# Rows turned by TensorE against rows turned by VectorE in 32x32 blocks behind a quadrant copy, in a fused cross-attention and channel-mix kernel

**Profiler page.** The page is one execution under the profiler, slowest core; times in us unless marked ns, Lnnn a source line. Parts: engine busy times, 40 slices in busy tenths (PEclk is TensorE's granted clock), DMA queues, the critical chain, the costliest instruction groups (busy, mean ns, idle before and its releaser), DMA issues. The chain is left out here.

```text
span 1833.4 us, 24430 instructions
## 1 busy us (share of the span) xinstructions
PE 1786.5 (97%) x9232; PEld 1429.9 (78%) x9232; DVE 1347.3 (73%) x2067; ACT 1092.3 (60%) x1611; POOL 783.6 (43%) x608
## 2 busy tenths in 40 slices
PE   7789999999999999999999999989999999999999
PEld 6567777777777777777777777767788888888887
DVE  5677777777777777777777777677788778778855
ACT  5376676666766666766767667655545445444542
POOL 4254544445455455444454454542323233233332
PEclk9899999999999999999999999999999999999999
DMA  9600111311201311011032011221111211211201
GB/s 316 211 24 18 53 36 40 94 45 41 70 18 52 92 30 64 29 47 64 31 86 70 18 52 47 75 87 69 47 47 62 76 47 46 92 47 46 69 24 46
DMA packets 84229, 115.82 MB, mean 63 GB/s; under 512 B 24080, under 2 KB 32656, under 8 KB 84112
## 3 DMA queue, kind: packets, MB, share of 16 engines
q1 hardware_dynamic: 78464, 105.87, 17.7%
q10 hardware_dynamic: 5648, 8.39, 1.2%
HBM read 72.30 MB, written 41.94 MB: 62 GB/s over the span
## 5 line engine op out<-in xcount | busy, mean ns | idle before, releaser
L794 POOL TENSOR_TENSOR e_l<-e,e_h 128x512 fp32r<-128x512 f32 x256 | 325.8, 1295 | 598.0 <-ACT e_h L733 598.0
L853 DVE TENSOR_TENSOR res<-px,inv 64x512 f32<-64x512 f32 x128 | 88.9, 695 | 269.6 <-ACT inv L743 269.5
L51 PE MATMUL pq<-x_h,wq_h 128*128 128x512 f32 x512 | 215.0, 420 | 1.7 <-DVE x_l L837 1.7
L51 PE MATMUL py<-wo_h,o_h 128*128 128x512 f32 x500 | 201.2, 402 | 2.1 <-DVE xr L871 2.1
L52 PE MATMUL pq<-x_l,wq_h 128*128 128x512 f32 x512 | 201.1, 393 | 0.0
L53 PE MATMUL pq<-x_h,wq_l 128*128 128x512 f32 x512 | 200.5, 392 | 0.0
L52 PE MATMUL py<-wo_l,o_h 128*128 128x512 f32 x500 | 198.2, 396 | 0.0
L53 PE MATMUL py<-wo_h,o_l 128*128 128x512 f32 x500 | 197.9, 396 | 0.0
L740 ACT ACTIVATE inv<-px 64x512 f32<-64x512 f32 x128 | 75.9, 593 | 182.0 <-PE px L617 182.0
L798 POOL TENSOR_TENSOR o_l<-o,o_h 128x512 fp32r<-128x512 f32 x128 | 166.4, 1300 | 13.6 <-ACT o_h L747 13.6
L848 DVE TENSOR_REDUCE nmax<-pg 128x8 fp32r<-128x1024 f32 x128 | 157.0, 1227 | 7.6 <-PE pg L579 3.7
(11 more groups left out here) (223 smaller groups left out, 4618.8 us busy)
## 6 DMA issues: line engine op xcount, KB each, us to landing
rows<-in_x_dram SPq DMA_DIRECT2D x16, 1024.0 KB, 5.8
xr<-in_x_dram SPq DMA_DIRECT2D x64, 256.0 KB, 2.9
x_scratch<-xr SPq DMA_DIRECT2D x64, 256.0 KB, 2.0
out_dram<-res SPq DMA_DIRECT2D x15, 1024.0 KB, 5.2
x<-x_scratch SPq DMA_DIRECT2D x12, 1024.0 KB, 7.8
rows<-x_scratch SPq DMA_DIRECT2D x4, 1024.0 KB, 7.3
wraw<-in_L_xattn_Wk_dram SPq DMA_DIRECT2D x2, 1024.0 KB, 10.3
wraw<-in_L_xattn_Wv_dram SPq DMA_DIRECT2D x2, 1024.0 KB, 8.2
```

What stands on the lines that cost most here:

```text
L51: nc.tensor.matmul(out, w_h, x_h, start=first, stop=False)
L794: nc.gpsimd.tensor_tensor(e_l[:, h, :], e32[:, h, :], e_h[:, h, :], ALU.subtract).then_inc(el_done, 1)
L853: nc.vector.tensor_tensor(res0[DH:P, :], px[DH:P, 0, :], inv0[DH:P, :], ALU.mult)
```

**Timings so far.**

| what | value |
|---|---|
| time, median of 3 (lowest to highest) | 1835.45 us (1833.53 to 1836.91) |
| profiled execution: its own time, its span | 1835.24 us, 1833.4 us |
| TensorE busy | 1786.5 us, 97% |
| VectorE busy | 1347.3 us, 73% |
| ScalarE busy | 1092.3 us, 60% |
| GpSimd busy | 783.6 us, 43% |
| part 2, window 100 to 1140 us: VectorE, GpSimd busy | 772.37, 510.86 of 1040 us |
| part 3, one tile, window 1443.26 to 1478.60 us: TensorE, VectorE, ScalarE, GpSimd busy | 35.34, 27.43, 17.18, 11.90 of 35.34 us |
| transfer by all DMA queues | 115.82 MB |

**Task.**

```python
x = x + xattn(layernorm(x), ctx, ctx, mask)   # 16 heads of 64, 128 keys per batch
x = x + ffn(layernorm(x))

def ffn(x):
    x_prev = concat([zeros, x[:, :-1]], axis=1)
    xr = mu_r * x + (1 - mu_r) * x_prev
    xk = mu_k * x + (1 - mu_k) * x_prev
    r = sigmoid(xr @ W_r.T)
    k = square(relu(xk @ W_k.T))
    return r * (k @ W_v.T)
```

**Modification.** The rows are first copied by DMA from SBUF to SBUF, in 16 transfers per tile, each from one quadrant of 32 partitions to one quadrant, so that a block of 128 feature columns lands in its own quadrant. VectorE then turns the copy in blocks of 32x32, in four instructions of 128x512 per tile. The features come out in another order, so Wq, W_k, W_r and the mu vectors are read in that order too. In part 2 the low part of the rows is now formed by GpSimd. ScalarE's four copies per tile in part 3 go. The first tile of each part is still turned by TensorE. The preparation of a tile is placed by x_tile: the transfers 4 steps ahead of the tile's first query product, VectorE's blocks 3 and 2 steps ahead.

```diff
+QD = 32
+QUADS = P // QD
+
+
+def rows_to_quadrants(sp, to, rows, landed):
+
+    for a in range(QUADS):
+        for q in range(QUADS):
+            sp.dma_start(to[a * QD:(a + 1) * QD, q::QUADS, :], rows[q * QD:(q + 1) * QD, :, a * P:(a + 1) * P]).then_inc(landed, 16)
+
+LANDED = 16 * QUADS * QUADS
...
-            v = w.rearrange("(c p) n -> p c n", p=P)
+            v = w.rearrange("(p c) n -> p c n" if w is d["Wq"] else "(c p) n -> p c n", p=P)
...
+        rows_q = [in_wraw(f"rows_q{i}", i, [P, TT * QUADS, P], F32) for i in range(2)]
...
+        def x_tile(s, steps_ahead):
+
+            for n in range(1, TILES):
+                if s == PAIRS * n - AHEAD - steps_ahead - (n > 1):
+                    return n
+            return None
...
+                    n = x_tile(s, 4)
+                    if n is not None:
+                        sp.wait_ge(xn_ready, TT * n + TT)
+                        if n > 1:
+                            sp.wait_ge(q_mm, PAIRS * (n - 1))
+                        rows_to_quadrants(sp, rows_q[n % 2], xa, xq_in)
...
-                    for c in x_chunks(s):
-                        pe.wait_ge(exp_done, s + 1)
-                        transposes(T + 1, c)
...
-                    act.wait_ge(xt_done, DC * n + c + 1)
-                    nc.scalar.activation(x_h[:, n % 2, c, :], x_bank(n, c), ACT.Identity).then_inc(xh_done, 1)
+                    act.wait_ge(xt_done, DC * n + (DC if n else c + 1))
+                    x_t = x_t32[n % 2][:, c, :] if n else x_banks[c]
+                    nc.scalar.activation(x_h[:, n % 2, c, :], x_t, ACT.Identity).then_inc(xh_done, 1)
...
+                def x_lo(n, c):
+                    pool.wait_ge(xh_done, DC * n + c + 1)
+                    nc.gpsimd.tensor_tensor(x_l[n % 2][:, c, :], x_t32[n % 2][:, c, :], x_h[:, n % 2, c, :], ALU.subtract).then_inc(xl_done, 1)
...
+                    for half in range(2):
+                        n = x_tile(s, 2 - half)
+                        if n is not None:
+                            x_lo(n, 2 * half)
+                            x_lo(n, 2 * half + 1)
...
-                def x_lo(n, c):
-                    dve.wait_ge(xh_done, DC * n + c + 1)
-                    nc.vector.tensor_tensor(x_l[n % 2][:, c, :], x_bank(n, c), x_h[:, n % 2, c, :], ALU.subtract).then_inc(xl_done, 1)
+                def first_x_lo(c):
+                    dve.wait_ge(xh_done, c + 1)
+                    nc.vector.tensor_tensor(x_l[0][:, c, :], x_banks[c], x_h[:, 0, c, :], ALU.subtract).then_inc(xl_done, 1)
+
+                def transpose_rows(n, c):
+                    dve.wait_ge(xq_in, LANDED * n)
+                    nc.vector.transpose(x_t32[n % 2][:, c, :], rows_q[n % 2][:, :, c::DC]).then_inc(xt_done, 1)
...
-                    for c in x_chunks(s):
-                        x_lo(T + 1, c)
+                    n = x_tile(s, 2)
+                    if n is not None:
+                        transpose_rows(n, 2)
+                        transpose_rows(n, 3)
...
+                    n = x_tile(s, 3)
+                    if n is not None:
+                        transpose_rows(n, 0)
+                        transpose_rows(n, 1)
...
+            if n < LAST:
+                sp.wait_ge(xn_done, T3 * (n + 2))
+                if n == 0:
+                    sp.wait_ge(wt_mm, DC * len(W))
+                else:
+                    sp.wait_ge(xt_cp, DC * (n + 1))
+                rows_to_quadrants(sp, rows_q3, xn, xq3_in)
...
-            if not (type(n) is int and n == LAST):
-                for c in range(DC):
-                    transposes(n + 1, c)
...
-                xt_copy(n + 1)
...
+                dve.wait_ge(carry, n + 2)
+                for c in range(DC):
+                    dve.wait_ge(xq3_in, LANDED * (n + 1))
+                    nc.vector.transpose(xt[:, c, 1:1 + N3], rows_q3[:, :, c::DC]).then_inc(xt_cp, 1)
```

More of the change, by code:

```diff
@@ L367, in two_banks, with in_wraw @@
             return ctx.enter_context(nc.psum_tensor(name, [P, 2, 512], F32))
-        def in_wraw(name, third, shape):
-            return nc.alloc_sbuf_tensor_at(name, shape, F32R, offset=t["wraw_at"] + third * 4 * DC * D)
+        def in_wraw(name, third, shape, dt=F32R):
+            return nc.alloc_sbuf_tensor_at(name, shape, dt, offset=t["wraw_at"] + third * 4 * DC * D)
         def here():
@@ L389, in part2 @@
         x_h = in_wraw("x_h", 0, [P, 2, DC, TOK])
+        rows_q = [in_wraw(f"rows_q{i}", i, [P, TT * QUADS, P], F32) for i in range(2)]
         at["x_l1"] = here()
-        x_l = [in_wraw("x_l0", 2, [P, DC, TOK]), sb("x_l1", [P, DC, TOK], F32R)]
+        x_t1, x_l1 = both_types("x_t1", "x_l1", [P, DC, TOK])
+        x_t32 = [in_wraw("x_t0", 2, [P, DC, TOK], F32), x_t1]
+        x_l = [in_wraw("x_l0", 2, [P, DC, TOK]), x_l1]
         at["q"] = here()
@@ L412, in part2 @@
         xr_in, x1_out = [sem(f"xr_in{j}") for j in range(TT)], [sem(f"x1_out{j}") for j in range(TT)]
-        xh_done, xl_done = sem("xh_done"), sem("xl_done")
+        xq_in, xh_done, xl_done = sem("xq_in"), sem("xh_done"), sem("xl_done")
         q_mm, qh_done, ql_done = sem("q_mm"), sem("qh_done"), sem("ql_done")
@@ L426, in part2 @@
         KK, VV = 2, 4
-        x_banks_first = [px[:, 0, :], px[:, 1, :], py[:, :], psc[:, 0, :]]
-        x_banks = [psc[:, c % 2, :] for c in range(DC)]
+        x_banks = [px[:, 0, :], px[:, 1, :], py[:, :], psc[:, 0, :]]
         y_banks_last = [psc[:, 0, :], psc[:, 1, :], pq[:, :], py[:, :]]
@@ L439, in place @@
             return s // PAIRS, s % PAIRS
-        def x_bank(n, c):
-            return x_banks[c] if n else x_banks_first[c]
         def output_at(s):
@@ L456, in maxima_group @@
             return g if (s + 1) % GROUP == 0 and 0 <= g < UNITS // GROUP else None
-        def x_chunks(s):
-            T, p = place(s)
-            return {3: (0, 1), 4: (2, 3)}.get(p, ()) if 0 <= T < TILES - 1 else ()
+        def x_tile(s, steps_ahead):
[3 more added lines that the diff above has]
+            return None
         def opens_batch(p, T):
@@ L482, in load_x @@
                 def load_x(n):
-                    sp.wait_ge(xt_done, DC * n)
+                    if n == 1:
+                        sp.wait_ge(xt_done, DC)
+                    else:
+                        sp.wait_ge(xq_in, LANDED * (n - 1))
                     sp.dma_start(xa[:, :, :], x_t[n]).then_inc(xa_in, 16)
@@ L520, in _ @@
                         load_v(b + 1, 0)
-                    if p == 5 and 0 <= T < TILES - 2:
+                    if p == 3 and 0 <= T < TILES - 2:
                         load_x(T + 2)
@@ L527, in _ @@
                         load_v(b, 1)
+                    n = x_tile(s, 4)
[4 more added lines that the diff above has]
+                        rows_to_quadrants(sp, rows_q[n % 2], xa, xq_in)
                     if s == UNITS - PAIRS - 2:
-                        sp.wait_ge(xt_done, DC * TILES)
+                        sp.wait_ge(xq_in, LANDED * (TILES - 1))
                         load_first_rows()
@@ L548, in _, with first_transposes @@
             def _(pe):
-                def transposes(n, c):
+                def first_transposes(c):
                     if c == 0:
-                        pe.wait_ge(xn_ready, TT * n + TT)
+                        pe.wait_ge(xn_ready, TT)
                     for j in range(TT):
-                        last = nc.tensor.transpose(x_bank(n, c)[:, j * P:(j + 1) * P], xa[:, j, c * P:(c + 1) * P], ident[:, :])
+                        last = nc.tensor.transpose(x_banks[c][:, j * P:(j + 1) * P], xa[:, j, c::DC], ident[:, :])
                     last.then_inc(xt_done, 1)
@@ L559, in query @@
                         pe.wait_ge(ql_done, u)
-                    if p == 0:
-                        pe.wait_ge(xl_done, DC * n + DC)
                     w = slice(p * P, (p + 1) * P)
                     for k in range(DC):
+                        if p == 0:
+                            pe.wait_ge(xl_done, DC * n + k + 1)
                         last = split_passes(nc, pq[:, :], t["wq_h"][:, k, w], t["wq_l"][:, k, w],
@@ L590, in scores @@
                     T, p = place(s)
-                    if x_chunks(s - 1):
-                        pe.wait_ge(xl_done, DC * (place(s - 1)[0] + 1) + x_chunks(s - 1)[-1] + 1)
                     if s % GROUP == 0:
@@ L643, in _ @@
                 for c in range(DC):
-                    transposes(0, c)
+                    first_transposes(c)
                 for s in range(-AHEAD, UNITS + OUT_LAG - TT):
@@ L691, in _ @@
                         for c in range(2):
-                            ffn_transposes(0, c)
+                            ffn_transposes(c)
                         pe.wait_ge(x1_done, UNITS - TT)
@@ L768, in _ @@
                         o_hi(s - 1)
-                    for c in x_chunks(s):
[L770 to L776, removed]
+                    for half in range(2):
+                        n = x_tile(s, 2 - half)
```

(66 more changed lines are left out.)

**Predicted.** TensorE, busy 97% of the span, was taken to bound both parts, with VectorE taking over in part 3. Gains of 24 us in part 2 and 13 us in part 3 sum to 37 us: 1798 us, range 1780 to 1826.

**Effect.** Run time went up by 4.6%.

The kernel became slower: 1920.55 us (median of 4, 1919.35 to 1922.51) against 1836.11 us. The ratio is 1.0463, with a 95% interval of 1.0445 to 1.0482.

The account below looks back on a forecast made before the run.

Parts of the forecast that it names:

- Taking the transposes off TensorE gives at most 50 us: Both parts: 16 transposes per tile leave TensorE, 1.67 us per set, 30 sets; ceiling of the gain 50 us, giving 1785 us.
- In part 2 nearly all of 25 us is gained, since VectorE is busy only 772 of 1040 us: Part 2: VectorE has room for the blocks; nearly all of 25 us gained, less some microseconds where a copy lands late.
- The copy takes 9 to 10 us, from 0.4 to 0.5 us per issue and a landing of 2.3 us: Part 3: sixteen issues plus landing make 9 to 10 us, so VectorE waits 3 to 4 us for the copy.
- The blocks take 0.7 us each, 2.8 us per tile: VectorE, each tile: four 128x512 blocks, estimated at 2.8 us from its other instructions of that size, about 0.7 us each.
- VectorE's round in part 3 becomes 34.6 to 35 us and takes over from TensorE: Part 3: VectorE's cycle passes TensorE's 33.6 us per tile after a few tiles; 12 us gained rather than 25.
- The strongest way to end slower: blocks of 1.1 us and a copy of 14 us, 1910 us: Part 3 cycle about 42 us, 15 tiles cost 100 us more against 25 us gained in part 2; slower's chance 0.09.

**Why the prediction was wrong.**

I forecast 1798 us, range 1780 to 1826; the change made the kernel 84 us slower, 1836.11 to 1920.55 us. **The main cause is the copy in front of VectorE's 32x32 blocks: its 16 transfers of 64 KB have all landed only 11.7 to 13.4 us after the first issue, later than VectorE reaches the blocks, and VectorE, which works in order, stands still for it 154 us in all.** With the copy left out and all blocks kept, the kernel took 1800.73 us, ratio 0.9821 to the kernel before and 120 us less than the kernel after.

- *Taking the transposes off TensorE gives at most 50 us.* Right as a ceiling: the run without the copy is 32 us faster than the kernel before, and in its part 3 TensorE has no gaps at 33.4 to 33.6 us per tile, as I had worked out. In part 2 it gains only 0.73 of 1.7 us per tile (71.56 against 72.29); one step of each tile still lasts 9.88 us where the others last 8.7 to 9.0. That the blocks in VectorE's order make it long is likely, since TensorE's only wait there is for VectorE's maxima, but no run took the blocks out alone.
- *In part 2 nearly all of 25 us is gained, since VectorE is busy only 772 of 1040 us.* This step failed, and with the wrong sign: part 2 lost 33 us. The forecast allowed some microseconds for a late copy without working them out; they were 48.7 us of waiting. A share over the whole part says nothing of where in a step the copy must have landed. The transfers are issued when the rows are ready and the blocks stand one step of 8.7 to 9.0 us later; a copy of 11.7 to 13.4 us misses that by 2.6 to 4.3 us, two of the blocks add 2.1 us before VectorE's next link, and TensorE waits for what VectorE makes then. With the rows prepared and copied one step earlier in part 2 the tile went from 74.28 to 71.57 us and the kernel from 1920.55 to 1882.25 us.
- *The copy takes 9 to 10 us, from 0.4 to 0.5 us per issue and a landing of 2.3 us.* Mis-sized. One issue of these transfers takes 0.60 us, they start 0.64 us apart, 16 in a row took 10.2 to 11.5 us, and in part 3 the copy took 11.7 to 13.3 us. I had taken the issue time from transfers of another shape, the loads of the values.
- *The blocks take 0.7 us each, 2.8 us per tile.* Mis-sized: 1.07 us each, 4.09 us per tile. This term does not decide the outcome, since the kernel without the copy, at 1800.73 us, has the same blocks of 4.07 us per tile.
- *VectorE's round in part 3 becomes 34.6 to 35 us and takes over from TensorE.* The mechanism was right and the two terms above made it too short. With the measured ones, 27.4 us of other work, 4.1 of blocks, 1.1 for GpSimd's seed and a wait of 6.7 (93.6 us over 14 tiles) make 39.3 us; measured are 596.0 us for 15 tiles and one k phase of 11.2, so 39.0 us per tile. With 8 of the 16 transfers issued by ScalarE's queue in part 3 the wait fell to 4.0 us a tile and the time to 1877.13 us. The forecast's gain was also added up too high: 34.6 to 35 us against 35.34 are 5 to 11 us over 15 tiles, where it says 12 and its sum takes 13.
- *The strongest way to end slower: blocks of 1.1 us and a copy of 14 us, 1910 us.* I gave ending slower 9 in 100, and the total came near, in part by luck. The copy was 1 to 2 us shorter than this, and the reason for 1.1 us was wrong: by the median a block takes 1.09 us with GpSimd idle and 1.07 us beside it. The sum put 100 us on part 3 and a gain on part 2, where part 3 lost 53 us and part 2 lost 33.

Both repairs together, the earlier transfers in part 2 and two queues in part 3, gave 1837.83 us, ratio 1.0027 (1.0017 to 1.0037). They bring back the loss and no gain: part 3 still takes 550.9 us against 543.2 before. In 12 of its 15 rounds a load of 1 MB, issued 3 us ahead, is still on its way beside the copy, and the copy takes 9.1 to 10.7 us; in the three rounds without one it takes 7.0 to 7.2. With four transfers of 256 KB on one queue the same rounds gave 8.4 to 10.0 us with the load and 5.4 to 6.8 without. That the load, and not the copy's own bytes, holds back the rest of the gain is likely; no run moved the load.

TensorE's clock is not the cause. In part 3 of the kernel after it was at the lower of its two levels (1.2 and 2.4 GHz; granted clock 0.50 or 0.51) for 13.6 us in three stretches, each after TensorE had waited for VectorE's low parts, which costs 7 of the 84 us at the most.

The Trainium skill, page "DMA: Bandwidth & Descriptors", section "Rules for kernel authors", tells to coalesce many small transfers and says "under 64 KB you're paying mostly overhead". The runs agree that coalescing pays, here for transfers of just 64 KB: in part 2 the same 1 MB in the same 512-byte pieces landed after 11.7 to 13.4 us as 16 transfers of 64 KB and after 5.3 to 7.2 us as 4 of 256 KB.

**What to carry to other kernels.**

Before work is moved from a full engine to one behind a copy, the copy's time from ready rows to the last landing is to be laid against the consumer's place in its own order, step by step; a busy share of 74% hides a consumer that is late at exactly one point. A copy made of many small transfers is priced by issues times their distance (here 16 x 0.64 us) and not by its bytes alone; where it is late, placing it a whole step ahead or splitting it over queues helped here. Once the issues were fast here, its time went with the large load in flight beside it. A transfer that starts in a round and is needed in the same round hides only behind the work that its consumer still has (here 5.7 us in part 3); when that consumer sets the round's length, the rest of it is added to the round.

**What the runs showed of the hardware.**

- A 32x32-block transpose of 128x512 f32 on VectorE takes 1.07 us, a plain copy with the same strided read 0.63 us. The Trainium skill, page "Vector Engine (DVE) Microarchitecture Reference", section 3.8, calls the transpose "Pipelined to sustain one element per cycle per lane". By that rule, with the copy at the same pace, I would estimate a transpose as long as the copy; the trace does not agree, and the measurement decides.
- The transposes (1.04 to 1.11 us) and GpSimd left each other alone, the plain copies and GpSimd did not. GpSimd's differences, all instructions of the line, in the kernel after and with plain copies (ns least/median/most):

```profile
L1194 POOL TENSOR_TENSOR dx<-xt x64: 1035/1042/1494, 1285.3 to 1875.2; 128x512 f32<-128x512 f32 x64
```

```profile
L1194 POOL TENSOR_TENSOR dx<-xt x64: 1037/1433/2307, 1276.5 to 1872.6; 128x512 f32<-128x512 f32 x64
```

  The median rises from 1.04 to 1.43 us. So a shorter instruction of VectorE saved nothing where GpSimd ran beside it. The Trainium skill, page "SBUF — State Buffer", section "SBUF: two separate sides", says that GpSimd and some instructions of VectorE, those in a 2-port performance mode among them, exclude each other for a whole instruction. The plain copies, 0.60 us at the least and 1.49 us at the most, look like that; whether they ran in such a mode no run shows.
- 1 MB from SBUF to SBUF in 512-byte pieces landed, counted from its first issue, after 5.3 to 7.2 us as 4 transfers on one queue, 7.0 to 7.2 us as 16 on two queues and 11.7 to 13.4 us as 16 on one queue. With a 1 MB load from HBM issued 3 us ahead the first two took 8.4 to 10.0 and 9.0 to 11.7 us; the third stayed at 11.7 to 13.0 us, set by its own issues.
